# Expert routing in a decoder layer pair: one one-hot match in four and the split of the weight on GpSimd, sixteen match buffers, unrolled

## The edit

The weight is split into its three bf16 parts by GpSimd instead of VectorE. Every fourth match is made by GpSimd, the other three by VectorE, each with a semaphore of its own. There are sixteen match buffers instead of eight. The loops of VectorE and TensorE are written out.

```diff
-    MATCHES = 8
+    MATCHES, BY_POOL = 16, 4
...
+        def of_pool(i):
+            return i % BY_POOL == BY_POOL - 1
+
+        def make_match(engine, i):
+            return engine.tensor_scalar(match[:, i % MATCHES], rank_no[:], rank[:, i:i + 1], None, ALU.is_equal)
...
             for k in range(PARTS):
                 if k == 2:
-                    pool.wait_ge(parts_ready, 1)
+                    pool.wait_ge(weight_ready, 1)
+                    nc.gpsimd.tensor_copy(head[:, 0], weight[:]).then_inc(part_step, 1)
+                    pool.wait_ge(part_step, 1)
+                    nc.gpsimd.tensor_copy(part[:, 0], head[:, 0]).then_inc(part_step, 1)
+                    nc.gpsimd.tensor_tensor(rest[:], weight[:], head[:, 0], ALU.subtract).then_inc(part_step, 1)
+                    pool.wait_ge(part_step, 3)
+                    nc.gpsimd.tensor_copy(head[:, 1], rest[:]).then_inc(part_step, 1)
+                if k == 3:
+                    pool.wait_ge(part_step, 4)
+                    nc.gpsimd.tensor_copy(part[:, 1], head[:, 1]).then_inc(part_step, 1)
+                    nc.gpsimd.tensor_tensor(part[:, 2], rest[:], head[:, 1], ALU.subtract).then_inc(part_step, 1)
+                    pool.wait_ge(part_step, 6)
                 of = where[:, k] if k < 2 else part[:, k - 2]
                 nc.gpsimd.tensor_tensor(content[:, :, k * E:(k + 1) * E], by_tile(onehot),
                                         of.unsqueeze(2).to_broadcast([P, NTILE, E]), ALU.mult).then_inc(content_ready, 1)
+            pool.wait_ge(rank_ready, 1)
+            for i in range(NTILE):
+                if of_pool(i):
+                    if i >= MATCHES:
+                        pool.wait_ge(placed, i - (MATCHES - 1))
+                    make_match(nc.gpsimd, i).then_inc(match_pool, 1)
...
-            def place(i, u, first=False, last=False):
-                pe.wait_ge(match_ready, i + 1)
+            pe.wait_ge(content_ready, PARTS)
+            for i in range(NTILE):
+                if of_pool(i):
+                    pe.wait_ge(match_pool, i // BY_POOL + 1)
+                else:
+                    pe.wait_ge(match_dve, i - i // BY_POOL + 1)
                 for c in range(TI):
-                    mm = nc.tensor.matmul(ps_place[:, c, 0:PARTS * E], match[:, u, c * P:(c + 1) * P], content[:, i],
-                                          start=first, stop=last)
+                    mm = nc.tensor.matmul(ps_place[:, c, 0:PARTS * E], match[:, i % MATCHES, c * P:(c + 1) * P], content[:, i],
+                                          start=i == 0, stop=i == NTILE - 1)
                 mm.then_inc(placed, 1)
-
-            pe.wait_ge(content_ready, PARTS)
-            for u in range(MATCHES):
-                place(u, u, first=u == 0)
-            with pe.Fori(1, NTILE // MATCHES - 1) as j:
-                for u in range(MATCHES):
-                    place(j * MATCHES + u, u)
-            for u in range(MATCHES):
-                place(NTILE - MATCHES + u, u, last=u == MATCHES - 1)
...
-            then(nc.vector.tensor_scalar(weight[:], prob[:], 0.5, None, ALU.mult))
-            then(nc.vector.tensor_copy(head[:, 0], weight[:]))
-            nc.vector.tensor_copy(part[:, 0], head[:, 0])
-            then(nc.vector.tensor_tensor(rest[:], weight[:], head[:, 0], ALU.subtract))
-            then(nc.vector.tensor_copy(head[:, 1], rest[:]))
-            nc.vector.tensor_copy(part[:, 1], head[:, 1])
-            nc.vector.tensor_tensor(part[:, 2], rest[:], head[:, 1], ALU.subtract).then_inc(parts_ready, 1)
+            nc.vector.tensor_scalar(weight[:], prob[:], 0.5, None, ALU.mult).then_inc(weight_ready, 1)
             dve.wait_ge(totals, 1)
...
-            then(nc.vector.tensor_reduce(rank[:], by_tile(ahead), AX.X, ALU.add))
-
-            def match_tile(i, u, first=False):
-                if not first:
-                    dve.wait_ge(placed, i - (MATCHES - 1))
-                nc.vector.tensor_scalar(match[:, u], rank_no[:], rank[:, bass.ds(i, 1)], None, ALU.is_equal).then_inc(match_ready, 1)
-
-            for u in range(MATCHES):
-                match_tile(u, u, first=True)
-            with dve.Fori(1, NTILE // MATCHES) as j:
-                for u in range(MATCHES):
-                    match_tile(j * MATCHES + u, u)
+            nc.vector.tensor_reduce(rank[:], by_tile(ahead), AX.X, ALU.add).then_inc(rank_ready, 1)
+            dve.wait_ge(rank_ready, 1)
+            for i in range(NTILE):
+                if not of_pool(i):
+                    if i >= MATCHES:
+                        dve.wait_ge(placed, i - (MATCHES - 1))
+                    make_match(nc.vector, i).then_inc(match_dve, 1)
```

More of the change, by code:

```diff
@@ L2118, in route @@
         ps_place = ctx.enter_context(nc.psum_tensor("G_ps_place", [P, TI, 512], F32))
-        chain, shifted_ready, expo_ready, onehot_ready, parts_ready, content_ready, totals, counted, match_ready, placed = map(
-            sem, "chain shifted_ready expo_ready onehot_ready parts_ready content_ready totals counted match_ready placed".split())
+        chain, shifted_ready, expo_ready, onehot_ready, weight_ready, part_step, content_ready, totals, counted, placed = map(
+            sem, "chain shifted_ready expo_ready onehot_ready weight_ready part_step content_ready totals counted placed".split())
+        rank_ready, match_dve, match_pool = map(sem, "rank_ready match_dve match_pool".split())
+        def of_pool(i):
+            return i % BY_POOL == BY_POOL - 1
+        def make_match(engine, i):
+            return engine.tensor_scalar(match[:, i % MATCHES], rank_no[:], rank[:, i:i + 1], None, ALU.is_equal)
         def by_tile(x):
```

## The computation

```python
logits = tokens @ gate_weight.T
probs = jax.nn.softmax(logits, axis=-1)
top1 = jnp.argmax(logits, axis=-1)
onehot = jax.nn.one_hot(top1, E, dtype=jnp.int32)
rank_e = jnp.cumsum(onehot, axis=0) - onehot
rank = jnp.sum(rank_e * onehot, axis=-1)
keep = rank < CAPACITY                                  # 512
weight = jnp.take_along_axis(probs, top1[:, None], axis=-1)[:, 0]
weight = (weight * keep).astype(tokens.dtype)
slot = jnp.where(keep, rank, 0)
dispatch = dispatch.at[top1, slot].add(tokens * keep[:, None])
h = gelu(einsum('ech,ehi->eci', dispatch, wi)); expert_out = einsum('eci,eih->ech', h, wo)
out = residual + weight[:, None] * expert_out[top1, slot]
```

## The kernel as it stood

| | |
|---|---|
| time, median of 3 | 2255.85 us (2253.13 to 2257.93) |
| the profiled execution's own time | 2251.59 us |
| its span in the profile | 2249.9 us |
| routing stage, first instruction to table written | 1943.7 to 1976.6 us |
| of this, the 64 matches on VectorE | 1957.9 to 1974.8 us |
| granted clock of TensorE, 1958.0 to 1971.5 us | 0.50 |
| granted clock, 1977 us to the end | 0.93 |
| busy in 1958.0 to 1971.5 (13.5 us) | TensorE 11.73, VectorE 13.50, GpSimd 0.00 us |

### One profiled run, no edit

The page is one execution under the profiler, slowest core; times in us unless marked ns, Lnnn a source line. Parts: engine busy times, 40 slices in busy tenths (PEclk is TensorE's granted clock), DMA queues, the critical chain, the costliest instruction groups (busy, mean ns, idle before and its releaser), DMA issues. The chain is left out here.

```text
span 2249.9 us, 59227 instructions
## 1 busy us (share of the span) xinstructions
PE 2069.8 (92%) x22904; PEld 1490.5 (66%) x22904; DVE 1404.9 (62%) x3143; ACT 1091.9 (49%) x2381; POOL 865.9 (38%) x1272
## 2 busy tenths in 40 slices
PE   8989999999999997979999999999999788569996
PEld 6678888888888874545666666666665566446664
DVE  2378888888888884735555565555555499822221
ACT  2233343434334331247777777777776278412221
POOL 2211111111111100026676766766766366424442
PEclk9999999999999998989999999999999699779998
DMA  7400000000000001210000000000000023503330
GB/s 247 140 3 0 0 0 0 0 0 0 0 0 0 1 1 50 93 32 2 1 1 1 1 1 1 1 1 1 1 1 2 1 75 112 187 16 109 112 112 19
DMA packets 51072, 74.60 MB, mean 33 GB/s; under 512 B 7233, under 2 KB 39702, under 8 KB 50888
## 3 DMA queue, kind: packets, MB, share of 16 engines
q1 hardware_dynamic: 47944, 65.79, 8.9%
q0 software_dynamic: 3072, 8.07, 1.1%
HBM read 52.40 MB, written 20.97 MB: 33 GB/s over the span
## 5 line engine op out<-in xcount | busy, mean ns | idle before, releaser
L425 PE MATMUL B_ps_m<-B_wo,B_oT 128*128 128x256 f32 x1024 | 234.5, 382 | 1.2 <-ACT B_oT L543 1.2
L383 PE MATMUL B_ps_m<-B_xT,B_wq 128*128 128x256 f32 x1024 | 229.1, 382 | 0.8 <-ACT B_xT L530 0.8
L383 PEld LDWEIGHTS B_ps_m<-B_xT,B_wq 128*128 128x128 f32 x1024 | 192.2, 190 | 39.2 <-ACT B_kT_group L519 14.1
L1549 DVE TENSOR_TENSOR D_att<-D_ps_s,D_dexp 128x1024 f32<-128x1024 f32 x128 | 156.7, 1225 | 96.6 <-ACT D_dexp L1363 84.5
L1109 POOL TENSOR_SCALAR_AFFINE_SELECT D_att<-D_att 128x1024 f32<-128x1024 f32 x128 | 139.7, 1092 | 201.0 <-DVE D_att L1549 201.0
L425 PEld LDWEIGHTS B_ps_m<-B_wo,B_oT 128*128 128x128 f32 x1024 | 189.6, 190 | 28.5 <-ACT B_oT L543 1.8
L1115 POOL TENSOR_TENSOR D_orms<-D_oms,D_half 128x32 f32<-128x32 f32 x32 | 173.7, 5428 | 12.4 <-DVE D_oms L1562 12.4
L600 DVE TENSOR_REDUCE B_mx<-B_ps_s 128x8 f32<-128x616 f32 x128 | 101.7, 794 | 108.1 <-PE B_ps_s L403 108.1
L525 ACT ACTIVATE B_qT<-B_ps_m 128x512 f32<-128x512 f32 x128 | 76.4, 597 | 166.2 <-PE B_ps_m L383 166.2
L1211 PE MATMUL D_ps_s<-D_q2T,D_kT 32*128 32x256 f32 x1024 | 147.7, 404 | 0.7 <-DVE D_att L1549 0.7
L1211 PEld LDWEIGHTS D_ps_s<-D_q2T,D_kT 32*128 32x128 f32 x1024 | 90.9, 186 | 68.6 <-issue 61.9
(11 more groups left out here) (319 smaller groups left out, 4465.2 us busy)
## 6 DMA issues: line engine op xcount, KB each, us to landing
A_xT<-in_xT SPq DMA_DIRECT2D x16, 512.0 KB, 4.5
res<-in_x SPq DMA_DIRECT2D x16, 512.0 KB, 4.1
x_d<-res SPq DMA_DIRECT2D x8, 1024.0 KB, 4.6
wi<-in_L_ffn_wi SPq DMA_DIRECT2D x8, 1024.0 KB, 4.9
wo<-in_L_ffn_wo SPq DMA_DIRECT2D x8, 1024.0 KB, 7.4
out<-E_fin SPq DMA_DIRECT2D x7, 1024.0 KB, 7.1
C_wgu<-in_L_ffn_gate_up SPq DMA_DIRECT2D x8, 512.0 KB, 3.6
C_wdn<-in_L_ffn_down_proj SPq DMA_DIRECT2D x8, 256.0 KB, 2.8
```

The lines of the kernel that those rows point to most:

```text
L383: last = nc.tensor.matmul(ps_m[:, bank, i * T:(i + 1) * T], wq[:, k, m * P:(m + 1) * P], xT[:, k], start=k == 0, stop=k == KD - 1)
L425: last = nc.tensor.matmul(ps_m[:, bank, 0:D], oT[:, q, r, t * P:(t + 1) * P], wo[:, r * Q + q], start=q + r == 0, stop=q + r == Q)
L1549: nc.vector.tensor_tensor(att[:, n % 2].rearrange("p h i -> p (h i)"), ps_s[:].rearrange("p a n -> p (a n)"), dexp[:, n % 2], ALU.mult).th ...
```

## A guess before measuring

VectorE's matches were taken to bound the table stage. Matches of 19 to 20 us instead of 16.8, contents 0.7 us later and about four matches made ahead gave +2 to +5 us, taken as +3.6: 2259.5 us, range 2253.0 to 2266.0.

## On the chip

About level: a run takes 0.40% more time than it did.

| | before | changed |
|---|---|---|
| time, median | 2253.11 us (20 runs) | 2260.53 us (20 runs, 2256.71 to 2266.68) |
| ratio to before | | 1.0040 (1.0031 to 1.0049) |
| span of the profiled execution | 2249.9 us | 2263.9 us |
| stage: GpSimd's first instruction to the table written | 1943.69 to 1976.60, 32.9 us | 1949.57 to 1991.18, 41.6 us |
| from there to the end | 273.3 us | 272.7 us |

The changed kernel is slower by 0.4%: by the ratio 9.0 us of 2253, while the two medians lie 7.4 us apart. The stage that was changed grew by 8.7 us in the profiled executions, and what comes behind it did not grow. The rest of the 14 us between the two spans stands ahead of the stage, which began 5.9 us later in this execution, in code that is the same in both; executions of one kernel differ by that much (2245 to 2258 us before).

The account below looks back on a forecast made before the run.

Parts of the forecast that it names:

- far tail: In the table stage, the opposite tail: a GpSimd match of 1 us or more, giving +9 us; no chance of its own stated.
- VectorE sets the pace: In the expert-table stage, VectorE's 64 matches take 16.89 us, one every 0.263 us; TensorE without waits needs 0.223 us a tile.
- the case without any hold-up: Matches run freely on both engines, TensorE's 14.3 us is left of 16.6: net about -1.7 us, time 2254.0 us; no chance stated.
- stand still: At the matches, VectorE's fast forms stop under a GpSimd instruction; a cast took 1.27 us so, 0.20 us with GpSimd idle.
- a GpSimd match costs 0.61 us: At GpSimd's matches, each was priced by a GpSimd copy of 512 elements, about 0.61 us.
- VectorE loses the whole of the GpSimd instruction: At the matches, VectorE stops for each whole GpSimd match, 0.61 us; where part overlaps, all matches take 19 to 20 us.
- 1.40 us forecast for four tiles: In the match loop, three VectorE matches plus one GpSimd match take 1.40 us instead of 1.05.
- the 22.4 us for all matches: In the match loop, all matches take 22.4 us instead of 16.8, or 19 to 20 us where part of each instruction overlaps.
- a head start: Before TensorE can start, VectorE makes four or so matches ahead, counted in the sum of +2 to +5 us.
- `content` 0.7 us later: Before the matches, GpSimd's six added small operations complete its contents 0.7 us later, and TensorE can't start without them.
- ranks 1.0 us earlier: Before the matches, the scan (1.21 us) runs under the second count, so the ranks come about 1.0 us earlier.

## Review

### Why the prediction was right in its mechanism and too small in its size

The main cause of the 0.4%: a match costs 1.56 us on GpSimd and 0.263 us on VectorE, and while GpSimd makes one, VectorE loses 0.78 us, three times what it was spared. So a quarter of the matches on GpSimd took 25.1 us, and the stage grew from 32.9 to 41.6 us. With all matches put back on VectorE and the rest of the change kept, it took 32.9 us, and the whole kernel 1.0008 (0.9991 to 1.0025) of the time before.

The forecast of 2259.5 us lies 1.0 us from the measured 2260.53, and much of that closeness is luck. It was a change of +3.6 us added to 2255.85 us, the median of three executions; over twenty the kernel before has 2253.11 us, 2.7 us less. The change itself was +9.0 us by the ratio (+7.4 by the medians), about twice the forecast or more. A change within 0.2% was held the likeliest (0.55), and the slowdown of more than 0.2% that came had 0.39. The prediction did name the case that came, a GpSimd match of 1 us or more with +9 us, as its far tail, but it showed no working for these 9 us.

Point by point:

- Forecast: VectorE sets the pace at 0.263 us a match, and TensorE could do 0.223. Right for the kernel before, but of no use, since neither engine came near these again. (For the case without any hold-up the prediction's own terms, 16.6 - 14.3 - 0.7, give a gain of 1.6 us and not 1.7; nothing hangs on it.) In the changed kernel TensorE waited twice for every four tiles, once for VectorE and once for GpSimd.
- Forecast: VectorE's matches stand still beside a GpSimd instruction. Right that they are held up, wrong that they stand still. It was read from one pair of rows, a VectorE cast that took 1.27 us under a GpSimd product and 0.20 us with GpSimd idle. With eight extra GpSimd matches that nobody read, VectorE's 64 took 24.72 us instead of 18.46, that is 0.78 us for each of the eight.
- Forecast: a GpSimd match costs 0.61 us, as the copy of 512 elements does. This is the step that failed. Alone, with VectorE idle, it takes 1.56 us, 2.6 times as much. The copy was of the same size but of another operation and type (f32 copied, against f16 compared to a number of its partition and written as bf16), and the trace before has no GpSimd group of the match's form. The prediction had a nearer row, the product of 512 elements that also writes bf16, 1.3 us, and made no use of it for this price. By its own rule, that VectorE loses the whole of the GpSimd instruction, four tiles would then take 3 x 0.263 + 1.3 = 2.1 us, which is too much.
- Forecast: VectorE loses the whole of the GpSimd instruction, some of it perhaps overlapped. It loses 0.78 of 1.58 us, about half. The whole is lost under a product, from which the rule was read: with GpSimd's matches taken away, one VectorE match under a product of 1.34 us still took 1.43 us. The two errors went against each other: 3 x 0.263 + 0.61 = 1.40 us forecast for four tiles, 1.57 measured.
- Forecast: overlap brings the 22.4 us for all matches down to 19 or 20, and a head start takes something more. This came to a loss of (19 - 48 x 0.263) / 16 = 0.40 to 0.46 us of VectorE's time for each GpSimd match; it was 0.78. VectorE's head start was two matches, both lengthened under GpSimd's products (1.43 us for the second), and the 16 groups of four tiles took 25.1 us. The 22.4 us without this discount, and with `content` 0.7 us later, would have given about +6 us.
- Forecast: ranks 1.0 us earlier, `content` 0.7 us later. Measured 1.5 us earlier and 0.5 us later. The gain was given back at once: the first VectorE matches, now under the last two GpSimd products, took 1.6 us longer (measured with all matches on VectorE).

Two limits ask for the same time here. GpSimd alone needs 16 x 1.56 = 25.0 us, and VectorE needs 48 x 0.263 + 16 x 0.78 = 25.1 us. So even with VectorE untouched by GpSimd, the 25.0 us would have stood. What a quicker GpSimd match would have left is open, since no run shows how VectorE's loss goes with its length. With one match in eight on GpSimd, only the second limit was left (GpSimd waited for buffers, 0.75 us for every eight tiles), and the stage still took 36.8 us.

By the Trainium skill (SBUF — State Buffer, "Who interferes with whom") a VectorE instruction in a 2-port mode and a GpSimd instruction share a pair of ports, and "the other fully blocks" for the whole instruction. The traces agree for a GpSimd product, under whose 1.34 us one VectorE match took 1.43 us. For a GpSimd match they agree that VectorE is held up, and not by how much: three VectorE matches pass within each 1.57 us. That VectorE's matches are in such a mode is shown by no run here. The same section has it that whoever issues first wins. With both engines busy throughout, GpSimd's match lost 0.02 us and VectorE's matches all the rest; only GpSimd matches that started behind a wait, with VectorE's already under way, took 0.2 us longer.

### What to carry to other kernels

Before work is shared between two engines, ask for the price of exactly this operation, with its types and its scalar, on the second engine; a copy of the same size does not give it, and if the trace has no such group, the range has to reach at least up to the dearest group of that size (here 1.34 us, and even that is less than the 1.56 measured). Then add what the helper takes from the first engine while it works: here each of its instructions cost VectorE three times what it saved. So a smaller share was less bad and no share was best: the stage took 41.6, 36.8 and 32.9 us with a quarter, an eighth and none of the matches on GpSimd (the ratios, 1.0040, 1.0023 and 1.0008, lie in the same order, but their intervals overlap). Work that is moved to the helper from ahead of the critical loop can cost the same way, when it comes to run beside the loop.

### What the runs showed of the hardware that was not expected

- GpSimd, 128x512, f16 compared with a number of each partition, written as bf16: 1.56 us alone. A copy of 128x512 f32 took 0.61 us and a product of two inputs (f32, written as bf16) 1.34 us in the same kernel.
- Between matches the loss is one-sided. Beside each other a GpSimd match went from 1.562 to 1.584 us, and VectorE's from a median of 348 to 693 ns. Of the three VectorE matches in each GpSimd match, one kept its 0.34 us and two were lengthened, to 0.69 and 0.77 us.
- In the kernel with one match in eight, GpSimd matches that started behind a wait took 1.79 us. In the trace VectorE's matches that were then under way kept their 0.34 us; that this is the 0.2 us was not tested.
- With other forms GpSimd loses too. In the changed kernel its cast of 128x64 (L2152) took 0.70 us beside VectorE's product (L2224); the same form took 0.24 us beside VectorE's scan (L2146).
- The written-out code and the sixteen buffers show no effect: with all matches on VectorE one started every 0.263 us, as before (342 ns long, 348 before). They were not tried by themselves.
